# The end of a graph network's last layer: two halves and a separate layer norm against five chunks with the norm and the store inside

### Which function is being tuned?

```python
out = segment_sum(h[src] * alpha, dst)            # per node, 4 heads of 64
out = relu(out.reshape(N, 256) + bias)
norm = sqrt(sum(out * out, axis=-1))
out = out / maximum(norm, 1e-12)
x = layernorm(x + out)                            # (x - mean) / sqrt(var + 1e-5)
return x
```

### What does the change do?

The three phases become one. `layer3_end` works in five chunks of five blocks. VectorE weighs chunk n + 1 before it adds x to chunk n and takes its statistics. ScalarE takes the Relu of a chunk, then the square of each block with the sum along the row (`accum_out`), the root for the chunk, the root of the variance of the chunk before, and writes that chunk's normed rows as an Identity with a scale and a bias for each row. SyncE stores a chunk when its five blocks are normed; the last chunk's store has four whole blocks, and the last 53 rows have a store of their own. The statistics are taken of 25 blocks instead of 26. The call of `layer_norm` behind layer 3 and the phase `finish` go.

The diff, cut to its core:

```diff
@@ -2984,10 +2984,13 @@
             trip(TRIPS - 1, False)
 
 
-def layer3_end(nc, st, ins):
-
+def layer3_end(nc, st, ins, out):
+
+    CHUNK = 5
+    PARTS = NL // CHUNK
     with ExitStack() as ctx:
         phase_end(nc, ctx)
+
         def sb(name, shape):
             return ctx.enter_context(nc.sbuf_tensor("l3z_" + name, shape, F32))
 
@@ -2995,79 +2998,135 @@
             return phase_semaphore(nc, ctx, "l3z_" + name)
 
         bias, per_weight, of_self = sb("bias", [P, D]), sb("per_weight", [P, NL, HEADS]), sb("of_self", [P, NL, HEADS])
-        squares, norm, per_norm = sb("squares", [P, NW]), sb("norm", [P, NW]), sb("per_norm", [P, NW])
-        loaded, chain, biased, relued, summed, rooted, x_added = (
-            sem(n) for n in ("loaded", "chain", "biased", "relued", "summed", "rooted", "x_added"))
-
-        halves = slice(0, HW), slice(HW, NL)
+        squares, norm, per_norm = sb("squares", [P, NL]), sb("norm", [P, NL]), sb("per_norm", [P, NL])
...
         block = ctx.enter_context(nc.Block())
         own = st.arena[:, 0:NL * D].rearrange("p (w f) -> p w f", w=NL)
         acc = st.acc[:, NL * D:NL * D + NL * ACC].rearrange("p (w f) -> p w f", w=NL)
         value = acc[:, :, 0:D]
+        full = N // P
+
+        def chunk(n):
+            return slice(CHUNK * n, CHUNK * (n + 1))
 
         @block.sync
         def _(sp):
             sp.dma_start(bias[:], ins["L3_bias"].partition_broadcast(P)).then_inc(loaded, 16)
+            x = st.x[:].rearrange("p (w f) -> p w f", w=NW)
+            for n in range(PARTS):
+                low, high = CHUNK * n, min(CHUNK * (n + 1), full)
+                sp.wait_ge(normed, CHUNK * (n + 1))
+                sp.dma_start(out[low * P:high * P, :].rearrange("(w p) f -> p w f", p=P), x[:, low:high, :]).then_inc(stored, 16)
+            sp.dma_start(out[full * P:N, :], st.x[0:N - full * P, full * D:(full + 1) * D]).then_inc(stored, 16)
             sp.wait_ge(loaded, 16)
+            sp.wait_ge(stored, 16 * (PARTS + 1))
 
         @block.vector
         def _(dve):
             done = [0]
 
             def link(ins_):
-
                 done[0] += 1
                 ins_.then_inc(chain, 1)
                 dve.wait_ge(chain, done[0])
 
+            def weigh(n):
+                here = chunk(n)
+                value4, own4 = (v[:, here].rearrange("p w (a c) -> p w a c", a=HEADS) for v in (value, own))
+                dve.tensor_tensor(own4, own4, of_self[:, here].unsqueeze(3).broadcast_to([P, CHUNK, HEADS, CH]), ALU.mult)
+                link(dve.tensor_tensor(value4, value4, per_weight[:, here].unsqueeze(3).broadcast_to([P, CHUNK, HEADS, CH]),
+                                       ALU.mult))
+                link(dve.tensor_tensor(value[:, here], value[:, here], own[:, here], ALU.add))
+                if n == 0:
+                    dve.wait_ge(loaded, 16)
+                dve.tensor_tensor(value[:, here], value[:, here], bias[:].unsqueeze(1).broadcast_to([P, CHUNK, D]), ALU.add
+                                  ).then_inc(biased, 1)
+
+            def add_x(n):
+                here = chunk(n)
+                dve.wait_ge(rooted, n + 1)
+                link(dve.tensor_single_scalar(norm[:, here], norm[:, here], 1e-12, ALU.max))
+                link(dve.reciprocal(per_norm[:, here], norm[:, here]))
+                for w in range(here.start, here.stop):
+                    last = dve.scalar_tensor_tensor(out=value[:, w, :], in0=value[:, w, :], scalar=per_norm[:, w:w + 1],
+                                                    in1=st.x[:, D * w:D * (w + 1)], op0=ALU.mult, op1=ALU.add)
+                link(last)
+                for w in range(here.start, here.stop):
+                    last = dve.bn_stats(stats[:, w, :], value[:, w, :])
+                link(last)
+                of = stats[:, here, :]
+                dve.tensor_tensor(total[:, here], of[:, :, 1], of[:, :, 4], ALU.add)
+                dve.tensor_tensor(square[:, here], of[:, :, 2], of[:, :, 5], ALU.add)
+                link(dve.tensor_tensor(diff[:, here], of[:, :, 1], of[:, :, 4], ALU.subtract))
+                dve.tensor_single_scalar(mean[:, here], total[:, here], 0.5, ALU.mult)
+                link(dve.scalar_tensor_tensor(out=diff[:, here], in0=diff[:, here], scalar=0.25, in1=diff[:, here],
+                                              op0=ALU.mult, op1=ALU.mult))
+                link(dve.scalar_tensor_tensor(out=var[:, here], in0=square[:, here], scalar=1.0 / D, in1=diff[:, here],
+                                              op0=ALU.mult, op1=ALU.add))
+                dve.tensor_single_scalar(var[:, here], var[:, here], EPS, ALU.add).then_inc(var_set, 1)
+
+            def factors(n):
+                here = chunk(n)
+                dve.wait_ge(var_rooted, n + 1)
+                link(dve.reciprocal(rstd[:, here], root[:, here]))
+                dve.scalar_tensor_tensor(out=shift[:, here], in0=mean[:, here], scalar=-1.0, in1=rstd[:, here],
+                                         op0=ALU.mult, op1=ALU.mult).then_inc(factors_set, 1)
+
             self_node = st.self_node[:].rearrange("p (w a) -> p w a", a=HEADS)[:, 0:NL, :]
-            dve.memset(squares[:], 1.0)
             link(dve.tensor_tensor(of_self[:], acc[:, :, D + HEADS:ACC], self_node, ALU.add))
             link(dve.tensor_tensor(per_weight[:], acc[:, :, D:D + HEADS], of_self[:], ALU.add))
             link(dve.reciprocal(per_weight[:], per_weight[:]))
             link(dve.tensor_tensor(of_self[:], of_self[:], per_weight[:], ALU.mult))
-            for half in halves:
-                count = half.stop - half.start
-                value4, own4 = (v[:, half].rearrange("p w (a c) -> p w a c", a=HEADS) for v in (value, own))
-                dve.tensor_tensor(own4, own4, of_self[:, half].unsqueeze(3).broadcast_to([P, count, HEADS, CH]), ALU.mult)
-                link(dve.tensor_tensor(value4, value4, per_weight[:, half].unsqueeze(3).broadcast_to([P, count, HEADS, CH]),
-                                       ALU.mult))
-                link(dve.tensor_tensor(value[:, half], value[:, half], own[:, half], ALU.add))
-                dve.wait_ge(loaded, 16)
-                dve.tensor_tensor(value[:, half], value[:, half], bias[:].unsqueeze(1).broadcast_to([P, count, D]), ALU.add
-                                  ).then_inc(biased, 1)
-            for n, half in enumerate(halves):
-
-                dve.wait_ge(relued, 2 * n + 2)
-                dve.tensor_reduce(squares[:, half], own[:, half], AX.X, ALU.add).then_inc(summed, 1)
-            dve.wait_ge(rooted, 1)
-            link(dve.tensor_single_scalar(norm[:], norm[:], 1e-12, ALU.max))
-            link(dve.reciprocal(per_norm[:], norm[:]))
-            for w in range(NL):
-                here = value[:, w, :]
-                dve.scalar_tensor_tensor(out=here, in0=here, scalar=per_norm[:, w:w + 1],
-                                         in1=st.x[:, D * w:D * (w + 1)], op0=ALU.mult, op1=ALU.add).then_inc(x_added, 1)
-            dve.wait_ge(x_added, NL)
+            weigh(0)
+            for n in range(PARTS):
+                if n + 1 < PARTS:
+                    weigh(n + 1)
+                if n:
+                    factors(n - 1)
+                add_x(n)
+            factors(PARTS - 1)
 
         @block.scalar
         def _(act):
-            for n, half in enumerate(halves):
+            def norm_rows(n):
+                act.wait_ge(factors_set, n + 1)
+                for w in range(CHUNK * n, CHUNK * (n + 1)):
+                    act.activation(st.x[:, D * w:D * (w + 1)], value[:, w, :], ACT.Identity, scale=rstd[:, w:w + 1],
+                                   bias=shift[:, w:w + 1]).then_inc(normed, 1)
+
+            def root_var(n):
+                act.wait_ge(var_set, n + 1)
+                act.activation(root[:, chunk(n)], var[:, chunk(n)], ACT.Sqrt).then_inc(var_rooted, 1)
+
+            for n in range(PARTS):
+                here = chunk(n)
                 act.wait_ge(biased, n + 1)
-                act.activation(value[:, half], value[:, half], ACT.Relu).then_inc(relued, 1)
-                act.wait_ge(relued, 2 * n + 1)
-                act.activation(own[:, half], value[:, half], ACT.Square).then_inc(relued, 1)
-            act.wait_ge(summed, 2)
-            act.activation(norm[:], squares[:], ACT.Sqrt).then_inc(rooted, 1)
-
-
-def layer3(nc, st, ins):
+                act.activation(value[:, here], value[:, here], ACT.Relu).then_inc(relued, 1)
+                act.wait_ge(relued, n + 1)
+                for w in range(here.start, here.stop):
+                    last = act.activation(own[:, w, :], value[:, w, :], ACT.Square, accum_out=squares[:, w:w + 1])
+                last.then_inc(summed, 1)
+                act.wait_ge(summed, n + 1)
+                act.activation(norm[:, here], squares[:, here], ACT.Sqrt).then_inc(rooted, 1)
+                if n:
+                    root_var(n - 1)
+                    norm_rows(n - 1)
```

(37 more changed lines are left out.)

### What does the profiler show before the change?

The page is one execution under the profiler, slowest core; times in us unless marked ns, Lnnn a source line. Parts: engine busy times, 40 slices in busy tenths (PEclk is TensorE's granted clock), DMA queues, the critical chain, the costliest instruction groups (busy, mean ns, idle before and its releaser), DMA issues. The chain is left out here.

```text
span 3289.8 us, 53353 instructions
## 1 busy us (share of the span) xinstructions
PE 2532.3 (77%) x11674; PEld 1234.3 (38%) x11675; DVE 1762.3 (54%) x4730; ACT 939.9 (29%) x2011; POOL 1257.8 (38%) x1243
## 2 busy tenths in 40 slices
PE   5999866766649999987699999989959936544440
PEld 2444322222215666653233333358842203222220
DVE  3444477777774121112288888844437766544447
ACT  1222155555532110002255555532310002111101
POOL 0000077777720000001167777721118006777750
PEclk9999977777769999998899999999979965555555
DMA  4333544444432222322588888820027523333321
GB/s 140 163 163 163 208 129 143 142 128 140 139 108 74 71 81 81 100 71 105 174 261 263 263 263 263 263 83 1 1 64 215 130 71 112 93 98 99 98 82 39
DMA packets 190141, 434.65 MB, mean 132 GB/s; under 512 B 50557, under 2 KB 90500, under 8 KB 186517
## 3 DMA queue, kind: packets, MB, share of 16 engines
q0 software_dynamic: 69056, 205.60, 21.3%
q1 hardware_dynamic: 109684, 163.93, 15.9%
q10 hardware_dynamic: 11104, 61.94, 4.6%
HBM read 332.09 MB, written 99.25 MB: 131 GB/s over the span
## 5 line engine op out<-in xcount | busy, mean ns | idle before, releaser
L1660 POOL DMA_INDIRECT l2e_from_src<-message_src_table,src x392 | 379.5, 968 | 275.9 <-POOLq L1656 104.7
L823 POOL DMA_INDIRECT l_ring<-relation_table,src_type x392 | 393.0, 1003 | 130.0 <-issue 77.5
L1834 PE MATMUL l2e_edge_sum<-l2e_w_mix,l2e_mix 128*128 128x512 f32 x776 | 361.1, 608 | 27.3 <-DVE l2e_mix L1699 25.7
L408 PE MATMUL rel_pair<-rel_weights,rel_x_t 128*128 128x512 f32 x832 | 360.3, 596 | 21.8 <-DMA rel_x_t<-in_x_t 21.8
L2617 POOL DMA_INDIRECT l3a_near_ring<-attention_table,src x196 | 212.9, 1086 | 304.9 <-PE l3a_bank L2777 181.2
L1669 ACT ACTIVATE l2e_hidden<-l2e_hidden 128x512 f32<-128x512 f32 x392 | 242.2, 630 | 251.7 <-DVE l2e_hidden L1740 234.1
L1740 DVE TENSOR_TENSOR l2e_hidden<-l2e_edge_sum,l2e_from_src 128x512 f32<-128x512 f32 x392 | 256.4, 687 | 10.2 <-PE l2e_edge_sum L1834 4.4
L408 PEld LDWEIGHTS rel_pair<-rel_weights,rel_x_t 128*128 128x128 f32 x832 | 159.1, 191 | 222.3 <-issue 222.3
L1386 PE MATMUL l_summed<-acc,l_few_counts 128*128 128x512 bf16 x600 | 203.5, 385 | 40.0 <-DVE acc L1219 31.3
L1834 PEld LDWEIGHTS l2e_edge_sum<-l2e_w_mix,l2e_mix 128*128 128x128 f32 x776 | 140.5, 191 | 249.1 <-issue 158.8
L1531 POOL MEMSET acc<- 128x13312 f32 x1 | 11.2, 11192 | 558.8 <-POOLq L650 558.8
(11 more groups left out here) (423 smaller groups left out, 4257.7 us busy)
## 6 DMA issues: line engine op xcount, KB each, us to landing
relation_table<-acc ACTq DMA_DIRECT2D x26, 2048.0 KB, 6.5
l_few_counts<-adjacency_table SPq DMA_DIRECT2D x50, 416.0 KB, 3.3
adjacency_table<-l_counts SPq DMA_DIRECT2D x25, 800.0 KB
l_few_counts<-adjacency_table SPq DMA_DIRECT2D x50, 384.0 KB, 3.9
l3a_row_bytes<-edge_byte_table SPq DMA_DIRECT2D x98, 192.0 KB, 3.5
l2e_dst_all<-dst_by_group_table SPq DMA_DIRECT2D x98, 128.0 KB
l2e_mix<-in_edge_attr_t SPq DMA_DIRECT2D x98, 128.0 KB
l2e_w_mix<-message_dst_table SPq DMA_DIRECT2D x98, 128.0 KB
```

What stands on the lines that cost most here:

```text
L408: last = pe.matmul(banks[b][:], x_t[:, h, k, :], st.rel_weights[:, b, :, k, :], start=(k == 0), stop=(k == KC - 1))
L823: pool.indirect_dma_start(ring[:, t % RING, :], None, st.rel_rows, bass.IndirectOffsetOnAxis(ap=st.src_type[:, t:t + 1], axis=0)).then_inc ...
L1660: pool.indirect_dma_start(from_src[:, k, :], None, st.src_rows, bass.IndirectOffsetOnAxis(ap=st.src[:, t:t + 1], axis=0)).then_inc(src_in[ ...
L1834: pe.matmul(edge_sum[k][:], mix[:, h, k * P:(k + 1) * P], w_mix[:, h, :], start=True, stop=True).then_inc(attr_summed, 1)
```

### How fast was the old version?

| | |
|---|---|
| time, median of 3 runs | 3295.49 us (3291.71 to 3296.66) |
| profiled execution, its own time | 3291.28 us |
| its span in the trace | 3289.8 us |
| VectorE busy over the span | 1762.3 us (54%) |
| ScalarE busy over the span | 939.9 us (29%) |
| TensorE busy over the span | 2532.3 us (77%) |
| first instruction of `layer3_end` on VectorE | 3204.57 us |
| first x added / first statistics / first normed row | 3243.90 / 3255.16 / 3266.03 us |
| first store issued | 3275.44 us |

### What happened to the run time?

The kernel needs nearly the same time, 0.47% less.

The changed kernel takes 3280.66 us against 3293.94 us before (medians of seven runs each): the ratio is 0.9953, with a 95% interval of 0.9941 to 0.9964. It is 13.3 us faster by the medians and some 15.5 us by the ratio.

The account below looks back on a forecast made before the run. The prediction took VectorE's own sequence and then the store to bound the kernel where the change acts. With 28.5 us leaving and 13.7 us added, net 14.8 us less, it gave 3281 us, range 3275 to 3288.

Parts of the forecast that it names:

- gone: sums of squares on VectorE, their wait, the one root: Between the weighting passes and the additions of x: the reductions and their wait leave VectorE's chain, 9.9 us less.
- gone: normed rows on VectorE: At the end of VectorE's chain: writing the normed rows leaves it, 8.5 us less.
- gone: two phase ends (barrier and clearing of semaphores): Before the statistics and before the store: phase ends of 1.3 us and 0.9 us go.
- store behind the last row, its further issues included: After the last norm: only 0.58 MB of 3.33 MB remains, about 7.9 us less; further issues add 0.4 us.
- small steps in five chunks instead of once: VectorE's small statistics steps, norm's maximum and reciprocal: 2.0 us a chunk, 10.3 less 2.2, so 8.1 us more.
- twelve more weighting instructions: In VectorE's weighting: twelve more instructions at about 0.16 us each add 1.9 us.
- last five rows on ScalarE: At the end of the last chunk: five normed rows on ScalarE at 406 ns each add 2.1 us.
- waits between the engines: In the last two chunks: waits between the engines add 1.2 us.
- What bounds the stage: From before 3206.27 us to the end: only VectorE's own sequence and then the store bound the kernel, one serial chain.
- ScalarE hidden until the last chunk: In each chunk: ScalarE needs some 6.5 us against VectorE's 11.7 us, so it stays hidden until the last chunk.
- The way to a slower kernel: VectorE's 60 or so short steps cost 0.5 us each, ScalarE stretches the last chunk: 20 us or more added; slower 0.03.

### Why was the prediction right?

The forecast was 14.8 us less than 3295.49 us, which gave 3281 us. The stage, from VectorE's first instruction of layer 3's end to the end of the span, fell by 15.7 us, and the median came to 3280.66 us. That it came so near to the forecast is in part luck: single runs lie between 3273.91 and 3281.38 us, and some terms of the sum were off both ways. **The main cause: the stage is one serial chain on VectorE with a store behind it, and the five chunks let ScalarE's share and all but the end of the store run beside that chain, so that it took 69.5 us where it took 85.2.** In the steady part a chunk takes 11.34 us, of which VectorE is busy for 10.99 and ScalarE for 6.13. With the same work in a single chunk, and so one store at the end, the stage took 94.0 us. About 7.6 of the 24.5 us between one chunk and five are the store; the rest is arithmetic that no longer takes turns, less the small steps (those on one value for each row) that every chunk repeats.

The balance of the stage, term by term (all in us; measured from the two traces, one of each kernel):

| term | forecast | measured |
|---|---|---|
| gone: sums of squares on VectorE, their wait, the one root | -9.9 | -9.9 |
| gone: normed rows on VectorE | -8.5 | -8.5 |
| gone: two phase ends (barrier and clearing of semaphores) | -2.2 | -2.2 |
| store behind the last row, its further issues included | -7.5 | -7.6 |
| small steps in five chunks instead of once | +8.1 | +5.9 |
| twelve more weighting instructions | +1.9 | +1.6 |
| x and statistics in five groups | 0 | +0.7 |
| last five rows on ScalarE | +2.1 | +2.6 |
| waits between the engines | +1.2 | +1.7 |
| sum | -14.8 | -15.7 |

- **What bounds the stage** was read rightly: VectorE's own sequence. That was tested: work put back on VectorE came back in the stage. With the sums of squares back on it the stage took 77.5 us, with the normed rows back 73.9, against 69.5. The times of the whole kernel are too rough for this: against the kernel before, the ratios were 0.9962 (0.9949 to 0.9974) and 0.9960 (0.9946 to 0.9974), and the changed kernel had 0.9953 (0.9941 to 0.9964). The 2.2 us of the two phase ends are read from the traces; no run put a phase back alone.
- **The store**: that only its last part stays behind the rows was read rightly. With a single store behind the last row the stage took 77.1 us, 7.6 us more, and the normed rows ran no faster without stores beside them (2.56 us for five against 2.57), so the early stores cost the engines nothing that shows. The forecast's 7.5 us came out by two slips that cancel. The 3.33 MB that it took for the store are all that the DMA queue moved in the last 90 us, with the 0.13 MB of the bias; the output has 3.20 MB, and the 2.62 MB that now leave early take 7.5 us at 348 GB/s, not 7.9. And it charged 0.4 us for further issues, but behind the last row stand two, as before.
- **ScalarE hidden until the last chunk** held. The forecast put 6.5 us on it in each chunk; it was 6.1, with five rows at 2.6 us instead of 2.0 and the two roots at 0.4 instead of the 1.2 that its sum leaves for them. At the end VectorE waits 1.07 us, since ScalarE finishes the last chunk's squares before it takes the root of the chunk before, and then 0.27 us for the last root.
- **Mis-sized: the small steps.** The forecast took 2.0 us a chunk, as an estimate, and wrote 10.3 us for five, which is 0.3 too much by its own figure. They take 1.62 (0.72 for factors, maximum and reciprocal, 0.90 for the statistics). The same seven steps of the statistics took 1.17 us before, with 0.18 to 0.20 us for one on 26 columns where one on 5 takes 0.15 to 0.17, and a reciprocal fell from 0.32 to 0.19 us. That term is 2.2 us smaller.
- **Mis-sized the other way: ScalarE's rows.** The forecast used 406 ns, the time of a plain copy of a row in another layer; with a scale and a bias that differ by row one takes 588 ns, and five take 2.57 us from first to last. The grouping of x and the statistics had no price in the forecast and costs 0.7 us: each group is followed by a wait for its last instruction. These and the waits give back 1.7 us of the 2.2.
- **The trade of the normed rows is worth less than the rows.** They took VectorE 8.5 us before, but with them put back the stage grew by only 4.4 us, because the last chunk's five rows stand on the path on whichever engine they run (1.70 us on VectorE, 2.57 on ScalarE), and ScalarE, freed of the rows, is ready sooner: VectorE's wait of 1.07 us fell to 0.27.
- **The way to a slower kernel** that the forecast named, small steps of 0.5 us with table loads in every chunk, didn't come: one table load of 1.28 us stands in the stage, as before, and the small steps are shorter, not longer.

The Trainium skill, page "ScalarE: Activation LUTs", section "What ACT_TABLE_LOAD costs", gives an activation with fixed scale and bias as 186 ns + 0.833 ns per column and about 93 ns more for each operand that is a value per partition. For 256 columns an estimate from it is 399 ns plain and 585 ns with both; the trace agrees, with 404 ns for a square and 588 for a normed row. The Trainium skill, page "VectorE: DVE Perf Modes", section "The TRN2 errata", gives an fp32 tensor_tensor as (N + 151)/0.96 ns, by which an estimate for 1280 columns is 1.491 us; the trace agrees, with 1.492. By that formula of the Trainium skill twelve more such instructions over the same columns would cost an estimated 1.9 us; in the trace it is 1.6, as two that don't depend on each other overlap by about 0.08 us.

### What carries over to other kernels?

Work taken off the busiest engine paid here only because it could run beside what stays there: moved to the idle engine without chunks, the same work made this kernel slower than before by 0.22%. One chunk and five were run, so whether another number is better is open. Price chunking by the number of short dependent steps (here 1.6 us for each chunk of 11.3), and count what stands behind the last chunk by itself, since nothing hides that: the last rows, the store's tail and the wait before the last factors. An instruction's price is to be taken from a row of the same form, with the same kinds of operands, not only of the same size.

### What did the runs show of the hardware that was not expected?

The tail of the store is not its size. In the changed kernel 6.8 us lie behind the last normed row. In the first 2.7 us about 0.52 MB go (196 GB/s), which is the size of the last four whole blocks; then 3.2 us go at 16 GB/s and a DMA share of 0.05. The kernel before shows the same behind its own store:

```profile
...
core 0: us, PE busy (x) PEld busy (x) DVE busy (x) ACT busy (x) POOL busy (x), PEclk, DMA share, GB/s
3275.44:3286.00 10.56, 0.00 (x0) 0.00 (x0) 0.00 (x0) 0.00 (x0) 0.00 (x0) 0.50 0.89 298
3286.00:3289.00 3.00, 0.00 (x0) 0.00 (x0) 0.00 (x0) 0.00 (x0) 0.00 (x0) 0.50 0.06 17
...
```

About 50 KB pass in those stretches (3.0 us at 17 GB/s, 3.2 us at 16), which is the size of the store of the last 53 rows, and their shares of 0.05 and 0.06 are about one of 16 DMA engines. A store of five whole blocks in the middle of the changed kernel has no such tail: it goes from 317 GB/s (3247.50 to 3249.00 us) to nothing (0 GB/s up to 3249.50). So the 53 rows seem to be moved by a single engine, after all else has gone, in both kernels. The Trainium skill, page "DMA: Bandwidth & Descriptors", section "Why a DMA increments its semaphore by 16 and not by 1", has a transfer split over the largest number of engines up to 16 that divides the outermost size of both its ends; for 53 that is 1. The trace agrees, with the shares of 0.05 and 0.06. A store of these rows in another shape was not tried, so what it would save is open.
